# Ranking the second edge list beside the first direction's sums instead of ahead of them, in a graph network with routed experts

## The chip, the cores and the metric

The kernel runs on one core of one Trainium2 chip. The metric is the device time of the whole program in microseconds (us). Three runs of the kernel before gave 3104.58, 3105.09 and 3108.71; the median is 3105.09.

## The reference, cut to what matters

A graph of 6250 nodes with rows of 256 numbers and 100000 edges. The mean of the neighbours' rows is taken over the edges in both directions, and a gated cell and a mixture of six experts (two for each node) follow.

```python
x_ln = layernorm(x)                                        # 6250 x 256
def conv(x, W, b, src, dst):                               # both directions
    agg = segment_sum((x @ W.T + b)[src], dst, 6250)
    return agg / maximum(count(dst), 1)[:, None]
inputs = concat(conv(x_ln, W_in, b_in, src, dst), conv(x_ln, W_out, b_out, dst, src))
gi, gh = inputs @ W_ih.T + b_ih, x_ln @ W_hh.T + b_hh      # 768 wide each
reset, gate = sigmoid(i_r + h_r), sigmoid(i_i + h_i)
x = x + (1 - gate) * x_ln + gate * tanh(i_n + reset * h_n)
x = x + two_best_experts(layernorm(x))                     # three 256 x 256 layers, 6 experts
```

## The kernel before, in words

The edges are unsorted. For the sums of one direction the kernel needs them in order of the receiving node, in tiles of 128 edges (782 tiles, stored as 784), and nodes in buckets of 128 (49 with nodes in them, NB = 50 with an empty one). Each direction has its own list. What follows is written out by hand for each engine's queue; semaphores alone order the engines.

**Ranking** (`positions(d)`, d is the direction). DVE makes for each bucket a one-hot over all 784 columns (L913), TensorE counts them (L1567), a prefix sum and small products give the bases, and then for each bucket TensorE computes the place of each key (L1594, L1595, four products) into a pair of PSUM banks, and DVE merges it into `position` with a predicated copy (L955). In the kernel before two buckets are placed at a time, and four bank pairs are used. Ranking of list one ends with `list_at` (L974); ranking of list two follows at once, with the second half of the layer norm (ACT: `ln_rows`, DVE: `low_rows`, SP: store of the split rows) between its pieces. Ahead of it TensorE folds the convolution weights into the gate weights (`fold_weights`, L1541, L1549) in six banks.

**Sort.** Of list one 480 tiles are sorted by TensorE: for each tile DVE makes a row one-hot times the payload (L986) and a column step (L989), or ACT makes the step for tiles 1 and 3 of each group of four (L619); TensorE adds four products (L1614, `sort_products`) into four banks. 16 buffers hold four groups; `sort_used` frees them. The other 304 tiles are scattered by POOL to DRAM, one indirect DMA each (L397), as soon as `list_at` is there; SP loads them back (L515) after the last one. `decode(0)` on DVE takes differences of the sums, adds the loaded list, and writes `gather_row`, the first 96 columns ahead of the others.

**First direction.** POOL gathers one tile of split rows with each indirect DMA (L436) into a ring of 16 tiles; SP passes the landings on in batches of four tiles (L529). DVE makes the node one-hots of a batch (L1080), and TensorE sums the rows of the bucket (`bucket_sum`, `visit`: four times L1687 and L1688). A batch that reaches into the next bucket is visited twice: 245 visits for 196 batches. Each visit also carries three tiles of the sort of list two (`visit_tiles` on DVE, `visit_step` on ACT, `sort_tile` on TensorE), and in the first 47 buckets there is one more tile for each bucket: 782 in all, about 16 a bucket. At a bucket's start TensorE loads its ends into registers (`bucket_batches`), waits for `evac_done` and clears the banks (L1670). DVE and ACT form the mean (L1103 to L1110, L611), ACT stores it. SP issues the experts' weights when the first indices are decoded (L519 to L522).

**Second direction.** `decode(1)` needs the whole sort of list two; it comes after the last bucket's mean. Then POOL gathers into a ring of 32 tiles, and gates, layer norm and routing run between the sums. The experts come last.

Of the kernel before, what the change touches and what calls it, by code (L numbers as in the profile page):

```python
# [13 lines left out]
F32 = mybir.dt.float32  # L14
F32R = mybir.dt.float32r
F16 = mybir.dt.float16
I32 = mybir.dt.int32
# [6 lines left out]
P = 128  # L24
# [16 lines left out]
VISITS = BATCHES - 1 + NB  # L41
KEY = 256
SORTED_TILES = 480
TILES = -(-EDGES // P)
VISIT_TILES = 3
# [4 lines left out]
PLACE_GROUPS = NB // 2  # L50
GROUPS = COUNT_GROUPS + PLACE_GROUPS
SORT_GROUPS = SORTED_TILES // GROUP
COUNT_LOW = (4, 6, 8, 10, 12)
PLACE_LOW = (1, 3, 5, 7, 9)
# [18 lines left out]
TILES_LIVE = -(-NODES // P)  # L73
MORE = TILES - VISITS * VISIT_TILES
SPLIT_PAIRS = (0, 8, 16, MORE // 2, NB // 2)
SPLIT_WEIGHTS = (0, 1, 2, 2, 2)
# [11 lines left out]
assert TILES_LIVE == NB - 1  # L88
assert MORE == NB - 3 and SORT_GROUPS % SETS == 0 and NB % 4 == 2


def gnn_moe_program(nc, x, edges, w, out, table, lists, means, routed):
    ctx = ExitStack()
    with ctx:
# [41 lines left out]
        def twin_sb(name, shape):  # L136
# [12 lines left out]
        key = carve("sort", [2, NS], I32)  # L149
        scratch = [carve("sort", [NS], I32) for i in range(3)]  # L150
        valid = carve("sort", [NS], F32)
        bucket = carve("sort", [NS], F16)
        prefix = carve("sort", [NS], F32)
        base_digits = carve("sort", [NS], F16)
        bucket_base = sb("bucket_base", [P, 1], F32)
# [26 lines left out]

        gather_row_0 = carve("live", [NS], I32)
        receiver_0 = carve("live", [NS])
        decode_work = [carve("live", [NS], I32) for _ in range(3)]
        assert 4 * (at["live"] - LIVE) >= WIDE_RING * 4 * D
# [58 lines left out]
        assert at["dense"] <= LIVE - sort_words  # L245
# [60 lines left out]
                 "list_at_ready list_zeroed list_in  merged sort_ready sort_used sort_summed column_ready half_ready receivers_ready "  # L306
# [21 lines left out]
        owners = banks[4:6]  # L328

        turned, rz_bank, n_bank, route_bank = banks[0], banks[1], banks[2], banks[3]  # L330
# [14 lines left out]
        def _(pool):  # L345
# [47 lines left out]
            pool.wait_ge(S["list_zeroed"], 12 * 16)  # L393
# [84 lines left out]
        def _(sp):  # L478
# [10 lines left out]

            for q in range(2):  # L490
# [49 lines left out]
        def _(act):  # L540
# [65 lines left out]
            for s_ in range(LN_GROUPS):  # L606
                ln_rows(s_)
# [1381 lines left out]
```

## Time and profile before

| | |
|---|---|
| median of 3 runs | 3105.09 us |
| the profiled execution | 3104.88 us |
| its span (first to last instruction) | 3103.2 us |
| PE / PEld busy | 2490.8 us (80%) / 1530.5 us (49%) |
| DVE / ACT / POOL busy | 1868.6 (60%) / 923.1 (30%) / 2181.1 us (70%) |
| mean granted clock of TensorE | 0.943 |

How to read it: the busy time of an engine is the sum over its instructions, and register, branch and semaphore instructions, as well as the issue of DMAs on SP and ACT, are not in it. PE is TensorE's products, PEld its weight loads. The granted clock is a share of 2.4 GHz. Times stand in us from the span's start. In brackets stands the idle time ahead of an instruction and what ended it; "issue" means that the engine waited for nothing that the profile shows.

### The profile page before, as it was taken

How to read it: one execution, taken by the hardware profiler on the slowest of the kernel's cores; microseconds unless marked ns; L12 is line 12 of the kernel's file. 1: busy time of each engine (PE TensorE's matmuls, PEld its weight loads, DVE VectorE, ACT ScalarE, POOL GpSimd, SP SyncE). 2: the span in 40 equal slices, each digit the busy share in tenths (PEclk: the TensorE clock that was granted, in tenths of full speed). 3: DMA queues.
4: the chain of work that ended last, by engine and by line, in shares of the span. 5: the costliest groups of instructions: out<-in, count | busy, mean ns of one | idle time of the engine just before them, and what ended most of it. 6: DMA issues, size and time to landing. Idle time of an engine off the chain costs nothing. (4 is left out here: it accounts for less than half of the span.)

```text
span 3103.2 us, 66046 instructions
## 1 busy us (share of the span) xinstructions
PE 2490.8 (80%) x14384; PEld 1530.5 (49%) x14385; DVE 1868.6 (60%) x5716; ACT 923.1 (30%) x1582; POOL 2181.1 (70%) x2133
## 2 busy tenths in 40 slices
PE   5658999788887888888885888888878888588895
PEld 2324555444444444444443555555555555377774
DVE  8897777666665655656554766666666766622221
ACT  6225666322222222222221211121111211144443
POOL 0477776477777777777767777777777777267775
PEclk9989999899999999999996999999999999699998
DMA  5130000333333333333333444444444444135553
GB/s 165 51 102 1 0 1 6 124 107 105 108 107 104 106 107 106 100 107 104 106 90 107 129 129 129 129 129 124 126 122 129 129 129 130 42 66 79 81 79 52
DMA packets 177150, 298.22 MB, mean 96 GB/s; under 512 B 50755, under 2 KB 122436, under 8 KB 177094
## 3 DMA queue, kind: packets, MB, share of 16 engines
q0 software_dynamic: 105536, 234.04, 29.2%
q10 hardware_dynamic: 44790, 35.90, 3.6%
q1 hardware_dynamic: 26768, 27.70, 2.8%
q14 instruction: 42, 0.34, 0.0%
q8 instruction: 14, 0.23, 0.0%
HBM read 255.56 MB, written 41.93 MB: 96 GB/s over the span
## 5 line engine op out<-in xcount | busy, mean ns | idle before, releaser
L436 POOL DMA_INDIRECT ring<-split_rows,live x782 | 797.0, 1019 | 286.5 <-issue 236.7
L436 POOL DMA_INDIRECT over<-split_rows,gather_row x782 | 773.1, 989 | 256.7 <-issue 231.7
L1614 PE MATMUL bank<-over,over 128*128 (+1 forms) x5048 | 912.8, 332 | 11.3 <-DVE over L989 5.3
L1614 PEld LDWEIGHTS bank<-over,over 128*128 (+1 forms) x5048 | 490.9, 98 | 366.6 <-issue 135.7
L397 POOL DMA_INDIRECT list<-sort,sort x304 | 318.5, 1048 | 204.5 <-DVE sort L974 106.7
L1687 PE MATMUL bank<-over,dense 128*128 x976 | 284.1, 393 | 160.2 <-SPq L529 83.6
L1687 PE MATMUL bank<-ring,dense 128*128 x980 | 277.0, 384 | 126.6 <-issue 56.5
L1688 PE MATMUL bank<-ones_col,dense 128*128 128x1 f16 x1956 | 326.8, 167 | 0.0
L619 ACT ACTIVATE over<-live,live 128x788 f16 x245 | 222.2, 946 | 289.4 <-PE bank L1614 179.6
L611 ACT ACTIVATE hi_mean<-bank,inv_count 128x256 f32<-128x256 f32 x99 | 47.0, 475 | 772.0 <-DVE inv_count L1107 521.7
L619 ACT ACTIVATE over<-live,sort 128x788 f16<-128x788 f16 x240 | 215.1, 944 | 153.2 <-PE bank L1614 105.1
L1687 PEld LDWEIGHTS bank<-over,dense 128*128 x976 | 96.9, 99 | 319.8 <-issue 235.5
L1687 PEld LDWEIGHTS bank<-ring,dense 128*128 x980 | 95.3, 97 | 310.0 <-issue 223.7
L986 DVE TENSOR_SCALAR over<-iota_cols,live,live 128x128 f16 x782 | 247.5, 346 | 0.7 <-PE bank L1614 0.7
L989 DVE TENSOR_SCALAR over<-iota_cols,live 128x788 f16 x537 | 235.1, 438 | 0.2
L1911 PE MATMUL bank<-over,over 128*128 128x256 f32 x864 | 206.2, 403 | 29.5 <-issue 27.8
L464 POOL DMA_INDIRECT out<-over,dense x108 | 174.7, 1618 | 77.5 <-issue 53.2
L1727 PE MATMUL bank<-dense,dense 128*128 128x256 f32 (+1 forms) x588 | 228.1, 388 | 0.2 <-DVE dense L1193 0.2
L1080 DVE TENSOR_TENSOR dense<-live,node_key 128x512 f32 x245 | 169.1, 690 | 81.1 <-DVE dense L1110 37.2
L1728 PE MATMUL bank<-w_gate_low,dense 128*128 128x256 f32 (+1 forms) x588 | 211.7, 360 | 0.0
L1729 PE MATMUL bank<-dense,dense 128*128 128x256 f32 (+1 forms) x588 | 210.0, 357 | 0.0
L986 DVE TENSOR_SCALAR over<-iota_cols,sort,sort 128x128 f32<-128x128 f16 x480 | 152.9, 341 | 90.1 <-PE bank L1614 89.5
(306 smaller groups left out, 3598.3 us busy)
## 6 DMA issues: line engine op xcount, KB each, us to landing
norm<-in_x SPq DMA_DIRECT2D x20, 640.0 KB, 4.4
ring<-split_rows,live POOLq DMA_INDIRECT x782
over<-split_rows,gather_row POOLq DMA_INDIRECT x782, 3.0
split_rows<-over SPq DMA_DIRECT2D x10, 640.0 KB, 3.4
in_edge_means<-dense ACTq DMA_DIRECT2D x50, 128.0 KB
dense<-in_x ACTq DMA_DIRECT2D x50, 128.0 KB
dense<-in_edge_means ACTq DMA_DIRECT2D x50, 128.0 KB
out<-dense ACTq DMA_DIRECT2D x25, 256.0 KB, 2.5
```

The lines of the kernel that those rows point to most:

```text
L397: g.indirect_dma_start(out=lists[0][:], out_offset=bass.IndirectOffsetOnAxis(ap=list_at[:, t_:t_ + 1], axis=0), in_=payload[:, 0, t_:t_ + ...
L436: g.indirect_dma_start(out=rings[d][:, i % ring_slots[d], :], out_offset=None, in_=table[:], in_offset=bass.IndirectOffsetOnAxis(ap=gather ...
L619: a.activation(out_, iota_half, ACT.Sign, scale=-1.0, bias=slot_of[d][:, bass.ds(t, 1)]).then_inc(S["column_ready"], 1)
L986: ins = e.tensor_scalar(words, iota_cols[:, 0:P], row_of[d][:, bass.ds(t, 1)], pay_word[d][:, bass.ds(t, 1)], ALU.is_equal, ALU.mult)
L989: ins = e.tensor_scalar(slots, iota_cols[:], slot_of[d][:, bass.ds(t, 1)], 2.0, ALU.is_le, ALU.mult)
L1614: ins = t.matmul(bank[h][:, 0:HS + 1], rows_(half), slots(h), start=False, stop=False, skip_group_check=True)
L1687: summed = t.matmul(sums[k][:, :], oh, rows, start=False, stop=False, skip_group_check=True)
L1688: ins = t.matmul(counts[k][:, 0:1], oh, ones_col[:], start=False, stop=False, skip_group_check=True)
L1727: t.matmul(o, a_hi, b_hi, start=first, stop=False, skip_group_check=True)
L1728: t.matmul(o, a_hi, b_lo, start=False, stop=False, skip_group_check=True)
L1729: return t.matmul(o, a_lo, b_hi, start=False, stop=last, skip_group_check=True)
L1911: ins = t.matmul(stream_bank[k][:, m * 2 * P:(m + 1) * 2 * P], w_stage[:, k, n_, c, m * P:m * P + P], right[:, k, c, :], start=(c == 0), s ...
```

## The change

- The ranking is cut into `payloads`, `count_keys`, `slot_counts`, `slot_bases`, `place_keys` and `slots_and_rows`. Keys are placed one at a time in two bank pairs (banks 0 to 3). The fold of the weights comes in two halves in banks 4 to 7: the first after key 25 of list one, the second after its last.
- After the ranking of list one the sort of list one starts: 512 tiles, with the second half of the layer norm and the row scales between its groups; 272 tiles are scattered. Only `payloads(1)` is left of list two ahead of `decode_rows(0)`.
- List two is ranked in the buckets 0 to 7 of the first direction (`rank_bucket`): one chunk ahead of the bucket's sums, one ahead of its last visit.
- It is sorted from bucket 8 on (`sort_bucket`): three groups of four tiles ahead of the sums and two ahead of the last visit, 196 groups, so the last stands in bucket 47. Visits carry no sort tiles.
- The fiftieth, empty bucket is left out of the first direction. `decode(1)` is split: `decode_rows(1)` comes before the mean of the last bucket.
- The expert weights are issued by ACT, after list two is ranked, and no longer by SP.
- Some buffers move; `owners` has banks for each direction.

The core of the diff:

```diff
+BUCKETS = -(-NODES // P)
+VISITS = BATCHES - 1 + BUCKETS
-SORTED_TILES = 480
+SORTED_TILES = 512
-VISIT_TILES = 3
+FIRST_TURNS = 2
+ROW_TURNS = 3
+COUNT_CHUNKS = ((0, 4), (4, 7), (7, 10), (10, 13))
+PLACE_CHUNKS = (0, 5, 10, 14, 19, 23, 28, 32, 37, 41, 46, 50)
+SORT_BUCKET = 8
+BURST = (3, 2)
+TURN = 4
...
 SyncE
-            sp.wait_ge(S["decoded"], 2)
-            sp.dma_start(r_w1, w["r_w1"].rearrange("(c p) n -> p c n", p=P)).then_inc(S["experts_in"], 16)
-            sp.dma_start(e_b3.rearrange("p e d -> p (e d)"), w["e_b3"].to_broadcast([P, NE * D])).then_inc(S["experts_in"], 16)
-            for n, name in enumerate(("e_w1", "e_w2", "e_w3")):
-                sp.dma_start(e_w[n].rearrange("p e c m -> p (e c) m"), w[name].rearrange("e (c p) n -> p (e c) n", p=P)
-                             ).then_inc(S["experts_in"], 16)
...
 ScalarE
+            act.wait_ge(S["ranked"], 1)
+            first_columns(0, FIRST_TURNS)
+            act.wait_ge(S["rows_scaled"], 1)
+            for s_ in range(LN_GROUPS):
+                ln_rows(s_)
+                first_columns(FIRST_TURNS + s_ * ROW_TURNS, FIRST_TURNS + (s_ + 1) * ROW_TURNS)
...
+            def bucket_columns(r, n_, limit=None):
+                first = n_ * sum(BURST)
+                ends = [min(e_, limit or e_) for e_ in (first, first + BURST[0], first + sum(BURST))]
+                later_columns(r, ends[0], ends[1])
+                spill_mean(r * TURN + (SORT_BUCKET + n_ - 1), (n_ + 1) % 2)
+                later_columns(r, ends[1], ends[2])
+            for j in range(SORT_BUCKET - 1):
+                spill_mean(j, j % 2)
+            act.wait_ge(S["ranked"], 2)
+            act.dma_start(r_w1, w["r_w1"].rearrange("(c p) n -> p c n", p=P)).then_inc(S["experts_in"], 16)
+            act.dma_start(e_b3.rearrange("p e d -> p (e d)"), w["e_b3"].to_broadcast([P, NE * D])).then_inc(S["experts_in"], 16)
+            for n, name in enumerate(("e_w1", "e_w2", "e_w3")):
+                act.dma_start(e_w[n].rearrange("p e c m -> p (e c) m"), w[name].rearrange("e (c p) n -> p (e c) n", p=P)
+                              ).then_inc(S["experts_in"], 16)
...
 VectorE
+            def place_keys(d, first, last):
+                for b in range(first, last):
+                    if b + GROUP < NB:
+                        onehot(b + GROUP, (b + GROUP) % 8, iota_bucket)
+                    v.wait_ge(S["place_summed"], d * NB + b + 1)
+                    e.copy_predicated(two(position), two(slot_step[:, onehot_at + b % 8, 0:NS].bitcast(U16)),
+                                      pairs[b % 2][:, :, 0:HS]).then_inc(S["merged"], 1)
+                    v.wait_ge(S["merged"], d * NB + b + 3)
...
+            first_groups(0, FIRST_TURNS)
+            row_scales()
+            for s_ in range(LN_GROUPS):
+                first_groups(FIRST_TURNS + s_ * ROW_TURNS, FIRST_TURNS + (s_ + 1) * ROW_TURNS)
+                low_rows(s_)
+            payloads(1)
+            decode_rows(0)
+            decode_receivers(0)
...
+            def rank_bucket(j, before, after):
+                begun = first_onehots(0, j, j % 2)
+                before()
+                if j:
+                    mean_a(j - 1, (j - 1) % 2, (j - 1) // 2)
+                more_onehots(begun)
+                after()
+            def sort_bucket(r, n_, limit=None):
+                ...
+                begun = first_onehots(0, r * TURN + (SORT_BUCKET + n_), n_ % 2)
+                later_groups(r, ends[0], ends[1])
+                mean_a(r * TURN + (SORT_BUCKET + n_ - 1), (n_ + 1) % 2, r * (TURN // 2) + (SORT_BUCKET + n_ - 1) // 2)
+                more_onehots(begun)
+                later_groups(r, ends[1], ends[2])
...
 TensorE
+            count_keys(0, 0, COUNT_GROUPS)
+            slot_prefix(0)
+            place_keys(0, 0, NB // 2)
+            fold_weights(0)
+            place_keys(0, NB // 2, NB)
+            pe.wait_ge(S["fold_done"], 1)
+            fold_weights(1)
...
-                    if d == 0:
-                        for i in range(VISIT_TILES):
-                            ins = sort_tile(at_ * VISIT_TILES + (past + i), i, at_)
...
                 with pe.If(hi > lo):
                     with pe.Fori(lo, hi) as b:
                         visit(b, True)
+                if between is not None:
+                    between()
                 visit(hi, False)
...
+            def sort_bucket(r, n_, limit=None):
+                ...
+                later_groups(r, ends[0], ends[1])
+                bucket_sum(0, r * TURN + (SORT_BUCKET + n_), n_ % 2, between=lambda: later_groups(r, ends[1], ends[2]))
+            rank_bucket(0, lambda: count_chunk(0), lambda: count_chunk(1))
+            rank_bucket(1, lambda: count_chunk(2), lambda: count_chunk(3))
+            rank_bucket(2, lambda: slot_prefix(1), first_place)
+            for j in range(3, SORT_BUCKET):
+                rank_bucket(j, lambda: place_chunk(2 * j - 5), lambda: place_chunk(2 * j - 4))
```

## Rows read from the trace of the kernel before

**Rows 1.** Windows: stretch and length, busy time (count) by engine, clock, DMA share, GB/s.

```profile
core 0: us, PE busy (x) PEld busy (x) DVE busy (x) ACT busy (x) POOL busy (x), PEclk, DMA share, GB/s
144.00:206.00 62.00, 32.09 (x131) 14.08 (x128) 52.14 (x88) 27.04 (x43) 48.59 (x45) 0.78 0.50 154
206.00:240.00 34.00, 16.59 (x89) 8.13 (x89) 33.17 (x49) 0.00 (x0) 25.93 (x27) 1.00 0.08 20
300.00:560.00 260.00, 260.00 (x1548) 151.09 (x1547) 184.37 (x581) 173.42 (x194) 176.53 (x170) 1.00 0.02 2
```

**Rows 2.** Lines L397 and L436: shortest/median/longest ns, first and last start; POOL's wait.

```profile
L397 POOL DMA_INDIRECT list<-sort,sort x304: 954/961/1877, 114.4 to 529.8; - x152
...
L436 POOL DMA_INDIRECT ring<-split_rows,live x782: 942/947/5559, 579.3 to 1613.1; - x196
L436 POOL DMA_INDIRECT over<-split_rows,gather_row x782: 940/946/1479, 1633.1 to 2644.6; - x196
...
  PE bank L1687: 7.3, 24
```

**Rows 3.** The list's load: its issue (timeline), its landing (DMA view), the first decode instruction.

```profile
531.97 0.33 SPq L515 DMA_DIRECT2D sort<-list  x1
...
sort<-list SPq DMA_DIRECT2D x1, 392.0 KB, 3.1
...
576.28 0.26 DVE L1032 TENSOR_SCALAR live<-bank 128x96 f32<-128x96 f32 x1 [8.02 <-PEq L1655]
```

**Rows 4.** DVE's timeline while it places list one: start, duration, instruction.

```profile
101.06 0.76 DVE L913 TENSOR_SCALAR over<-sort,iota_bucket 128x784 f16<-128x784 f16 x2
101.74 2.08 DVE L955 COPY_PREDICATED sort<-over,bank 128x784 f32<-128x784 uint16 x2
103.85 0.76 DVE L913 TENSOR_SCALAR over<-sort,iota_bucket 128x784 f16<-128x784 f16 x2
```

**Rows 5.** TensorE's timeline in the fold of the weights.

```profile
111.75 6.16 PE L1541 MATMUL bank<-ring,b_conv 128*2 128x512 f32 x14
117.85 10.59 PE L1549 MATMUL bank<-ring 128*128 128x512 f32 x32
```

**Rows 6.** DVE's timeline from the end of ranking two into the sort.

```profile
246.84 0.57 DVE L970 CAST sort<-sort 128x784 int32<-128x784 f32 x1
...
250.25 0.35 DVE L986 TENSOR_SCALAR over<-iota_cols,sort,sort 128x128 f32<-128x128 f16 x1 [0.49 <-DVE live L978]
```

**Rows 7.** Line L1614 (251 to 576 us) and line L619, as in rows 2.

```profile
L1614 PE MATMUL bank<-over,over x1920: 327/330/535, 251.0 to 575.8; 128*128 128x393 f16 x192
...
L619 ACT ACTIVATE over<-live,sort x240: 935/938/953, 247.3 to 566.5; 128x788 f16<-128x788 f16 x120
```

**Rows 8.** Timeline at a bucket's boundary, and the clears around a late bucket.

```profile
1006.73 0.16 PE L1704 MATMUL bank<-ones_col,zeros 128*128 128x1 f16 x1
...
1009.58 0.39 PE L1687 MATMUL bank<-ring,dense 128*128 x1 [0.34 <-issue]
1009.64 0.69 DVE L1080 TENSOR_TENSOR dense<-live,node_key 128x512 f32 x1 [1.04 <-issue]
...
1608.66 0.38 PE L1670 MATMUL bank<-zeros 128*128 128x512 f16 x1
...
1623.85 0.39 PE L1670 MATMUL bank<-zeros 128*128 128x512 f16 x1 [0.97 <-issue]
```

**Rows 9.** TensorE's timeline: visits in a row, second direction.

```profile
2023.87 0.39 PE L1687 MATMUL bank<-over,dense 128*128 x1 [0.50 <-issue]
...
2025.48 0.39 PE L1687 MATMUL bank<-over,dense 128*128 x1 [0.50 <-issue]
```

**Rows 10.** Waits of TensorE, 620 to 1600 us: us in total, times, longest.

```profile
PE bank L1687 <- SPq L529: 51.5, 64, 5.6
PE bank L1687 <- issue: 49.4, 128, 0.5
```

**Rows 11.** SP's issue of the three large expert weights, timeline.

```profile
586.25 10.44 SPq L522 DMA_DIRECT2D dense<-in_e_w  x3
```

More of the change, by code:

```diff
@@ L154, in gnn_moe_program @@
         base_digits = carve("sort", [NS], F16)
+        key = carve("sort", [2, NS], I32)
+        valid = carve("sort", [NS], F32)
         bucket_base = sb("bucket_base", [P, 1], F32)
@@ L658, in _, with later_columns @@
-            bucket_steps(0, 0, True, False)
-            for n_ in range(4):
-                with act.Fori(SPLIT_PAIRS[n_], min(SPLIT_PAIRS[n_ + 1], NB // 2 - 1)) as r:
-                    for k in (1, 0):
-                        bucket_steps(r * 2 + (2 - k), k, n_ < 3)
-                if n_ == 0:
+            def later_columns(r, first, last):
+                for g in range(first, last):
+                    act.wait_ge(S["sort_used"], r * (sum(BURST) * TURN) + (SORT_GROUPS + g + 1))
+                    act.sem_inc(S["turn"], 1)
+                    for i in ACT_TILES:
+                        slot_steps(1, r * (sum(BURST) * TURN * GROUP) + (g * GROUP + i),
+                                   slot_step[:, g % SETS * GROUP + i, :])
@@ new lines, in _ @@
+            act.dma_start(r_w1, w["r_w1"].rearrange("(c p) n -> p c n", p=P)).then_inc(S["experts_in"], 16)
[3 more added lines that the diff above has]
+                              ).then_inc(S["experts_in"], 16)
+            for part in range(3):
+                with act.Fori(part * TURNS // 3, (part + 1) * TURNS // 3) as r:
+                    for n_ in range(TURN):
+                        bucket_columns(r, n_)
+                if part == 0:
@@ L664, in _ @@
                     act.wait_ge(S["experts_in"], 5 * 16)
                     act.wait_ge(S["bias_clear"], 1)
-                for hi_, lo_, raw in weights[SPLIT_WEIGHTS[n_]:SPLIT_WEIGHTS[n_ + 1]]:
+                if part < 2:
+                    hi_, lo_, raw = weights[part]
                     a.copy(hi_, raw).then_inc(S["high_ready"], 1)
-            bucket_steps(NB - 1, 1, False)
-            spill_mean(NB - 1, 1)
+            left = LATER_GROUPS - TURNS * TURN * sum(BURST)
+            for n_ in range(TURN):
+                bucket_columns(TURNS, n_, left)
@@ L1562, in _ @@
                              skip_group_check=True)
-                def count_buckets(buckets, buffers, ready):
-                    for b, k in zip(buckets, buffers):
-                        pe.wait_ge(S["onehot_ready"], ready + k)
-                        for h in range(2):
-                            ins = t.matmul(banks[h][:, 0:HS], pick_row[:, bass.ds(b + (P - NB), P)],
-                                           slot_step[:, onehot_at + k, h * HS:h * HS + HS], start=False, stop=False,
-                                           skip_group_check=True)
-                    ins.then_inc(S["onehot_used"], 1)
@@ L1584, in _, with place_keys @@
                                    lower_bucket[:, 0:HALF], start=True, stop=True)
                 ins.then_inc(S["slot_prefix_ready"], 1)
-                pe.wait_ge(S["base_ready"], d + 1)
-                if d == 0:
-                    pe.wait_ge(S["spread_ready"], 4)
-                def place_bucket(b, k, pair, ready):
-                    pe.wait_ge(S["onehot_ready"], ready)
+            def place_keys(d, first, last):
+                for b in range(first, last):
+                    pe.wait_ge(S["onehot_ready"], d * 2 * NB + NB + b + 1)
+                    pe.wait_ge(S["merged"], d * NB + b + 1)
```

438 lines of the change are left out of this document (207 added, 231 removed).

## The prediction, made before the changed kernel was run

> **What bounds the kernel now.** I read the page's time slices first, then windows by stage, then single instructions where one stage hands over to the next. The profiled execution took 3104.88 us, its span is 3103.2, so 1.7 us lie around the span; it stands 0.2 us under the median of the runs. The sum below is made against the span. The reader is to see four stages.
>
> Until 579.3 us the path is a row of three: the ranking of list one, the ranking of list two, the sort of list one. The first scatter starts at 114.4, the first sort one-hot at 250.3, the first gather at 579.3 [rows 2, 3, 6]. Beside it POOL scatters from 114.4 to 529.8 and then waits, so the scatters are covered [rows 2]. In the sort TensorE has no gap: 260.00 busy in 260 us, DVE 184, ACT 173 [rows 1].
>
> Both gather stages go at POOL's pace: 781 intervals from 579.3 to 1613.1 are 1.324 us each [rows 2], of which a bucket of 16 tiles takes 21.2 us. TensorE stands close behind. In the stretch 620 to 1600 it waited only 51.5 us for landed rows, 64 times [rows 10], and part of that would be sequencer time without a wait: at 0.39 us each, the mean of its 128 issue gaps [rows 10], 25 us. What is left is some 27 of 980 us: TensorE needs about 20.6 us for a bucket that POOL delivers in 21.2. That is the number on which this forecast turns.
>
> From the last gather of the first direction to the first of the second lie 20.0 us [rows 2]; after that come 1470.1 us to the end (3103.2 less 1633.1), which the change does not touch but for index constants.
>
> **Front: list two leaves it.** The ranking of list two stood between 114 and 250. Without it the sort starts after list one is ranked, and the scatters are next to be late. Ranking one: the places go through two bank pairs instead of four, one bucket at a time. DVE's cadence was 2.79 us for two (101.06 to 103.85) [rows 4], 1.40 a key; four products at 0.167 us fit beside one merge, so nothing is lost. But half of the folded weights now stands in TensorE's queue after key 25. The fold took 6.16 and 10.59 us [rows 5]; its first half has two thirds of the first and half of the second, 9.4 us, of which DVE can hide one key, so I add 8. POOL starts at 122.4. There are 272 scatters instead of 304, at (529.8 − 114.4)/303 = 1.371 us: the last one starts 371.5 later, at 493.9. From the last scatter to the load of the list was 2.2 us, its landing 3.1 [rows 3], and from the first decode instruction to the first gather 3.0 (576.28 to 579.3) [rows 2, 3]: the first gather comes at 502.2, and with 0.5 for two semaphores 502.7.
>
> The sort must fit under that. TensorE ends its places near 117, does the other half of the fold (7.3) and clears by 126; 128 groups at 2.71 us (1920 products, 120 groups, from 251.0 to 576.1) [rows 7] end at 473. That leaves 20 us of cover for the layer-norm rows and the row scales, which go in between, on engines with a third of their time free [rows 1]. Without that cover each microsecond would count. The front gains 579.3 − 502.7 = 76.6 us. Bounds: 55 if the fold runs twice as slow and the layer-norm blocks stall the sort, 85 if the fold costs nothing.
>
> **Ranking in buckets 0 to 7.** DVE did list two in the front in pieces that it now does beside the gathers. A place chunk stands in TensorE's queue between visits, and starts on neither engine before the visits ahead of it are done, so chunks and visits add up. Buckets 3 to 7 have nine keys each: 9 × 1.40 = 12.6, four products before the first merge 0.8, DVE's register loads and key for the next bucket 2.2 (I take TensorE's, below), mean and next one-hot 2.9 (1006.73 to 1009.64) [rows 8], three visits at 1.61 and one of 0.97 [rows 9], 5.8: 24.3, rounded to 24 against POOL's 21.2. The ring holds 16 tiles and covers no standing deficit. Buckets 0 to 2 have short chunks and stay at POOL's pace: visit 12 ends at 12 × 5.30 + 3 + 1 = 68 us after the first gather. Five buckets bring 188, the last chunk 194, the last conversion of places 3.4 more (246.84 to 250.25) [rows 6], 198.
>
> Then ACT issues the expert weights, which SP did before. On SP the three large ones alone took 10.4 us [rows 11]. Queued behind them on ACT are the columns of every second tile of the first group, and TensorE waits for these. With both small ones 11.3, and a column of 0.95 [rows 7]: the first burst starts at 210. Bounds: 185 (chunks hidden, issues of 0.5 us) and 235 (TensorE at its lower clock beside the chunks, below).
>
> Does POOL slow down while DVE ranks beside it? From 206 to 240 DVE ranked 33.17 of 34 us and POOL issued 27 scatters [rows 1], 1.26 us each, less than the 1.371 of all, so the sum has no such term. Were POOL held for the 100 one-hots of 0.38 and 50 merges of 1.04 us [rows 4], 90 us would come on top of its own 170 for these buckets: 260 instead of 210, which is rival 5. The Trainium skill would have it so: "SBUF — State Buffer", section "Who interferes with whom", lets a vector operation on the shared port pair block GpSimd, and its section "SBUF: two separate sides" adds that DMA descriptors are then not written. The stretch from 206 to 240 does not agree.
>
> **Burst buckets, the large term.** Before, a bucket had 16 sort tiles in TensorE's queue; now 39 buckets (8 to 46) have 20. The same work is done in fewer buckets. For one bucket: five visits of four pairs, 0.97 each, 4.85; 20 tiles of four products at 0.167, 13.3; boundary with register loads, clears and first visit's gap 2.18 (1006.73 to 1009.58 less one tile, 0.67) [rows 8]; four sequencer gaps before visits. Such a gap is 0.64 after a visit (starts 1.61 apart, 0.97 of products) [rows 9] and 0.5 after sort products. All at 0.51: 22.4 and the split's own gap 0.5, 22.9; with 0.64 for the three back-to-back ones, 23.3. The formula is tried on a bucket of before that waited for no rows, four visits and twelve tiles: 3.88 + 8.0 + 1.53 + 1.8 = 15.2; from clear to clear it took 1623.85 − 1608.66 = 15.19 [rows 8]. I take 23.1. POOL's 21.2 is then no longer the bound: TensorE is, and POOL waits 1.9 us in each bucket for a free slot. DVE has five groups of 1.9 (184.37 busy in 96 groups of the sort) [rows 1], five one-hots of 0.7 [rows 8] and some 4 around them, 17; ACT ten columns of 0.95 [rows 7] and the mean, 11: both hidden. 39 × 23.1 = 900.9. Low end 21.2 (all sequencer time hidden behind the longer bursts), high end 23.8.
>
> After them one group (2.7), boundary and first visit (3.2), then the last 4.5 batches of gathers, 23.8 us at POOL's pace. The second direction's indices are decoded meanwhile, as the sort ended earlier, so the 20 us handover goes.
>
> **Sum.** First gather to first gather of the second direction: 210 + 900.9 + 5.9 + 23.8 = 1140.6, against 1633.1 − 579.3 = 1053.8: 86.8 later. Front: 76.6 sooner. Span 3103.2 + 10.2 = 3113.4, plus 1.7 around it and 0.2 to the median, 3115 us.
>
> **The rivals.**
> 1. POOL stays the bound in the bursts (faster). TensorE would have to hide its sequencer gaps: bursts have fixed buffers, so there are fewer register operations ahead of each tile. For it: in the sort, with the same fixed form, TensorE has no gap at all [rows 1]. Against it: gaps stand before visits and at boundaries, whose form stays. At 21.2 a bucket 39 × 1.9 = 74 us less: 3041; at half of that, 3078. It decides from 22.8 us a bucket down, where the sum equals the time before.
> 2. Ranking is dearer than 24 us a bucket (slower still). TensorE is about half busy there, and the granted clock was 0.78 from 144 to 206, when it waited for layer-norm blocks in between, but 1.00 from 206 to 240 with 16.59 busy of 34 [rows 1]. At the lower clock, 1.2 GHz, a place (1.33 us) no longer hides wholly and a visit costs 0.9 more, some 5 us in each of five buckets: 3140. It decides if the granted clock in buckets 3 to 7 reads well under 1.00.
> 3. The front gains less, since the sort with layer-norm work between ends after 495: 3130.
> 4. ACT's issues are cheap and chunks overlap the visits: burst start near 190, 3095.
> 5. POOL is held up beside the ranking, against the 27 scatters in 34 us [rows 1]: 50 us later, 3165.
>
> **How the numbers follow.** The forecast (bursts bound by TensorE near 23.1) has 0.42, rival 1 0.28, rival 2 0.13, rivals 3 and 4 0.07 each, rival 5 0.03. Within 0.2% (about 6 us, what a measurement can tell from no change) lie 0.10 of the forecast, half of rival 4 and 0.03 of rival 3: 0.17. Faster: rival 1, half of rival 4 and the low tail of the forecast, 0.36. Slower: 0.47. The range goes from 3045, near the foot of rival 1, to 3150, above rival 2; the likeliest case alone spans 3098 to 3132.
>
> **What would show each step.** First gather at 502 (495 to 520), last scatter near 494, sort ended by 480; merges 1.40 us apart with one hole of 8 us; buckets 3 to 7 24 us apart; 11 us of weight issues on ACT with TensorE idle behind them; clears 23.1 us apart from bucket 8 on, with POOL waiting for TensorE in each, where before it had 24 such waits in all [rows 2]; no hole between the two gather streams. Clears at 21.2 apart with TensorE waiting for rows would prove the main step wrong; a first gather after 520 the front.

## The result and the profile after

The changed kernel took 3079.71 us (median of 4, 3078.39 to 3082.32) against 3105.57 for the kernel before on the same chip: a ratio of 0.9916, 95% interval 0.9899 to 0.9933. The forecast was 3115, slower; it came out 35 us below that and 26 below the kernel before, faster. The measured time lies inside the stated range of 3045 to 3150, but on the other side of the time before. The profiled execution's span is 3078.4 us against 3103.2, 24.8 less.

The same lines as [rows 2], of the kernel after: shortest/median/longest ns, first and last start, and below them what GpSimd (POOL in the rows; DVE is VectorE, ACT is ScalarE, PE is TensorE) waited for in the gathers (us, times).

```profile
L401 POOL DMA_INDIRECT list<-sort,sort x272: 954/970/1414, 122.1 to 493.9; - x136
...
L440 POOL DMA_INDIRECT ring<-split_rows,live x782: 940/948/4817, 502.4 to 1610.2; - x196
L440 POOL DMA_INDIRECT over<-split_rows,gather_row x782: 942/946/1411, 1611.5 to 2620.4; - x196
...
  PE bank L1714: 54.5, 35
  DVE live L1047: 7.5, 1
```

The account follows from these starts. First gather: 502.4 for 579.3, 76.9 sooner. First gather to last gather of the first direction: 1107.8 for 1033.8, 74.0 longer. Last gather to the next direction's first: 1.3 for 20.0, 18.7 shorter. The rest: 1466.9 for 1470.1. Together −24.8. So the ranking and the sort, moved beside the gathers, gave back nearly all that the front had won, and the handover is most of what is left.

Of the 74.0 us, the groups by line (busy us, mean ns, idle time ahead) give 29.7 to longer gathers, before and after:

```profile
L436 POOL DMA_INDIRECT ring<-split_rows,live x782 | 797.0, 1019 | 286.5 <-issue 236.7
L440 POOL DMA_INDIRECT ring<-split_rows,live x782 | 826.7, 1057 | 289.6 <-issue 233.1
```

Waits for TensorE took 47.8 (49.0 for 1.2), and 3.6 came back in issue gaps. Where TensorE stood is in the windows, columns as in [rows 1], of the kernel after:

```profile
742.00:1580.00 838.00, 744.81 (x4637) 401.27 (x4636) 506.87 (x1507) 350.62 (x415) 650.86 (x608) 0.95 0.36 102
```

in its waits from 720 to 1560 us (us in total, times, longest),

```profile
PE bank L1714 <- SPq L528: 70.5, 32, 7.1
...
POOL ring L440 <- PE bank L1714: 24.0, 9, 19.3
...
PE bank L1714 <- issue: 14.4, 37, 0.5
```

in the same window of the kernel before,

```profile
742.00:1580.00 838.00, 686.48 (x4249) 350.46 (x4246) 502.04 (x1470) 202.30 (x239) 645.16 (x634) 0.99 0.37 105
```

and in a line of its waits from 620 to 1600 us that belongs beside [rows 10]:

```profile
PE bank L1670 <- issue: 53.3, 44, 1.5
```

Before, TensorE lost 49.4 us in 128 gaps ahead of visits and 53.3 in 44 at boundaries, 102.7 of 980 us, without a wait that the profile shows. After, the first kind is 14.4 of 840 us and the second has no row; in the same 840 us the kernel before has 40.9 and 46.4. That is the answer to the forecast. One bucket of the kernel after, TensorE's timeline from clear to clear, shows how:

```profile
1035.16 0.38 PE L1697 MATMUL bank<-zeros 128*128 128x512 f16 x1
1035.38 0.17 PE L1699 MATMUL bank<-ones_col,zeros 128*128 128x1 f16 x1
1035.40 0.38 PE L1714 MATMUL bank<-ring,dense 128*128 x1
...
1036.38 0.39 PE L1714 MATMUL bank<-ring,dense 128*128 x1
...
1037.98 0.39 PE L1714 MATMUL bank<-ring,dense 128*128 x1 [0.49 <-issue]
...
1039.55 0.39 PE L1714 MATMUL bank<-ring,dense 128*128 x1 [0.45 <-issue]
...
1040.52 5.54 PE L1639 MATMUL bank<-over,over 128*128 128x393 f16 x32
...
1045.90 0.38 PE L1714 MATMUL bank<-ring,dense 128*128 x1
...
1046.89 8.23 PE L1639 MATMUL bank<-over,over 128*128 128x393 f16 x48
1054.96 0.38 PE L1697 MATMUL bank<-zeros 128*128 128x512 f16 x1
1055.20 0.38 PE L1714 MATMUL bank<-ring,dense 128*128 x1
```

Behind a burst there is no gap: the clear follows it, the first visit follows the clear 0.24 us later, the second follows the first. The two clears shown are 19.80 us apart. Only the third and fourth visit show 0.49 and 0.45 us. Where the rows have landed the distance is 19.6 to 20.0, not 23.1. The 39 buckets from 726.84 to 1586.74 took 22.05 each, and GpSimd sets them: 608 gathers stand in the 838 us of the window above, one in 1.378 us, 16 of them in 22.05. In the kernel before it was 634, one in 1.322.

### The profile page after: what moved, and what is told of

It reads as the page before. It is cut to its first block and busy times, and to the rows that moved or that the text cites. A ratio compares the mean times of both kernels' runs of the same rounds, so it can differ in the third digit from the quotient of the medians.

```text
span 3078.4 us, 60616 instructions
## 1 busy us (share of the span) xinstructions
PE 2517.5 (82%) x14509; PEld 1551.9 (50%) x14510; DVE 1835.3 (60%) x5615; ACT 1051.7 (34%) x1744; POOL 2172.0 (71%) x2101
## 3 DMA queue, kind: packets, MB, share of 16 engines
q0 software_dynamic: 104512, 234.02, 29.7%
## 5 line engine op out<-in xcount | busy, mean ns | idle before, releaser
L440 POOL DMA_INDIRECT ring<-split_rows,live x782 | 826.7, 1057 | 289.6 <-issue 233.1
L1639 PE MATMUL bank<-over,over 128*128 128x393 f16 x5184 | 910.8, 336 | 14.0 <-DVE over L997 7.1
L1639 PEld LDWEIGHTS bank<-over,over 128*128 128x128 f16 x5184 | 509.4, 99 | 393.9 <-issue 31.9
L614 ACT ACTIVATE over<-live,live 128x788 f16<-128x788 f16 x392 | 342.8, 941 | 421.7 <-PE bank L1639 343.9
L401 POOL DMA_INDIRECT list<-sort,sort x272 | 282.9, 1040 | 204.7 <-DVE sort L978 114.8
L1714 PE MATMUL bank<-ring,dense 128*128 x976 | 293.7, 409 | 139.0 <-SPq L528 91.2
L994 DVE TENSOR_SCALAR over<-iota_cols,live,live 128x128 f32<-128x128 f16 x784 | 245.1, 345 | 144.6 <-PE bank L1639 144.6
L606 ACT ACTIVATE hi_mean<-bank,inv_count 128x256 f32<-128x256 f32 x98 | 46.4, 473 | 609.2 <-DVE inv_count L1117 363.5
L614 ACT ACTIVATE over<-live,sort 128x788 f16<-128x788 f16 x256 | 226.3, 942 | 69.7 <-PE bank L1639 68.5
L994 DVE TENSOR_SCALAR over<-iota_cols,sort,sort 128x128 f32<-128x128 f16 x512 | 163.1, 342 | 83.4 <-PE bank L1639 82.6
L1962 PEld LDWEIGHTS bank<-over,over 128*128 128x128 f32 x864 | 174.4, 203 | 59.3 <-issue 33.1
```

The lines of the kernel that those rows point to most:

```text
L401: g.indirect_dma_start(out=lists[0][:], out_offset=bass.IndirectOffsetOnAxis(ap=list_at[:, t_:t_ + 1], axis=0), in_=payload[:, 0, t_:t_ + ...
L440: g.indirect_dma_start(out=rings[d][:, i % ring_slots[d], :], out_offset=None, in_=table[:], in_offset=bass.IndirectOffsetOnAxis(ap=gather ...
L614: a.activation(out_, iota_half, ACT.Sign, scale=-1.0, bias=slot_of[d][:, bass.ds(t, 1)]).then_inc(S["column_ready"], 1)
L994: ins = e.tensor_scalar(words, iota_cols[:, 0:P], row_of[d][:, bass.ds(t, 1)], pay_word[d][:, bass.ds(t, 1)], ALU.is_equal, ALU.mult)
L1639: ins = t.matmul(bank[h][:, 0:HS + 1], rows_(half), slots(h), start=False, stop=False, skip_group_check=True)
L1714: summed = t.matmul(sums[k][:, :], oh, rows, start=False, stop=False, skip_group_check=True)
```

## Experiments

**Is it the fixed form of the burst, or its place?** The first edit addressed the bursts' operands by the loop's register (all code here is shortened):

```
-  ins = sort_products(lambda half: row_digit[:, buf, half, :], ...
+  buf = (r * 80 + g * GROUP) % SORT_BUFS + i
+  ins = sort_products(lambda half: row_digit[:, bass.ds(buf, 1), half, :]..., 
```

> In the bursts of the second sort TensorE's two operands are addressed with a buffer number computed from the loop's register, as the kernel before had it, while the order of the work stays that of the kernel after. Theory A (fixed buffers let TensorE's sequencer run ahead, so that the gaps of the register loads vanish behind the bursts): the shortest distance between two clears of the sums rises from 19.6 us to 22 or more, the 39 burst buckets go from 22.05 to 23 us each, and the time to 3110 to 3125 us. Theory B (the gaps of the kernel before were waits for rows or one-hots and the sequencer costs nothing either way): the distance stays within 0.3 us of 19.7, the time within 4 us of 3079.7.

3081.01 us (3078.23 to 3089.47), shortest distance between clears inside the stream 19.5. It tells nothing of the two theories: since 80 is a multiple of 16, the buffer number doesn't depend on the register, and the addresses were folded back into constants. It serves as a repeat, 1.3 us away. The next one hangs the number on a loaded value:

```
+  zero[:] = [pe.value_load(first_batch[0:1, 0, 0:1], ...)]      # once a bucket, holds 0
...
+  at_buf = (zero[0] + buf) % SORT_BUFS
-  lambda h: slot_step[:, buf, h * HS:h * HS + HS + 1]
+  lambda h: slot_step[:, bass.ds(at_buf, 1), h * HS:h * HS + HS + 1]...
```

> As the experiment with register buffers, whose addresses the compiler had folded back into constants: here the buffer number hangs on a value that TensorE loads into a register once a bucket, so two address instructions stand ahead of each sorted tile's products on its queue, 488 in all, and one register load more per bucket. Theory A (sequencer work costs TensorE time wherever it stands): the shortest distance between clears rises from 19.6 to 22 us or more (20 tiles at 0.1 to 0.2 us and a load), the buckets to 23 and more, the time to 3100 to 3130 us. Theory B (TensorE's queue holds work ahead, and the sequencer runs ahead of a burst whatever its form): distance 19.6 to 20.2, time within 6 us of 3080. Theory B would leave the run of products behind the burst's start, the order of the work and not the fixed form, as what took the gaps away.

3082.68 us (3080.33 to 3085.67), shortest distances 19.55 and 19.68. Theory A as tested falls: two address instructions per tile and one more register load per bucket cost TensorE nothing that shows inside bursts. But the run puts back the addresses of one operand only, and the kernel before had both by register. Nor is queued work enough by itself. In the kernel before,

```profile
1010.55 2.19 PE L1614 MATMUL bank<-over,over 128*128 x12
1013.18 0.39 PE L1687 MATMUL bank<-ring,dense 128*128 x1 [0.45 <-issue]
```

a gap stood behind a visit and twelve sort products, 3.2 us of work without a gap, and so from visit to visit. Visits start 3.60 us apart there (1009.58 to 1013.18): 0.97 and twelve times 0.167 are products, and 0.6 are left over, the same as between visits without a sort [rows 9]. A visit's products thus gave TensorE's sequencer (its register, branch and semaphore instructions, which the rows don't show) no lead; bursts of 32 or 48 do. Whether that is their length, or the rest of the addressing that they lack, no run here separates.

**The place of the burst.** All five groups between the visits, none ahead of the boundary, `BURST = (0, 5)`:

> All five groups of a bucket stand between its visits and none ahead of its boundary, so that TensorE runs from the last visit of a bucket straight into the register loads, clears and first visit of the next. Theory S (a burst ahead of the boundary is what hides the register loads): a gap of about 1.5 to 2 us comes back at each boundary, the shortest distance between clears rises from 19.6 to 21 to 21.6, and the buckets go from 22.05 to 22.5 to 23.5: 3095 to 3135 us. Rival (the loads are run ahead of anyway, since the wait for rows is longer than they are): no gap that is not a wait for rows, the distance stays under 20.2 and the time within 8 us of 3080; a single longer burst of 13.3 us may still hold rows up in the ring of 16 tiles, which would show as GpSimd's waits for TensorE above 49 us.

3120.67 us (3116.63 to 3121.48), ratio 1.0036 [1.0021, 1.0052], slower than before the change. Buckets of 23.25 us; time and bucket are as theory S said. Its reason is not. This kernel's waits, 720 to 1560 us:

```profile
PE bank L1714 <- DVE dense L1093: 90.6, 34, 3.1
...
POOL ring L440 <- PE bank L1714: 30.6, 36, 3.0
...
PE bank L1714 <- issue: 13.6, 33, 0.4
```

TensorE's timeline at a boundary:

```profile
1013.81 0.38 PE L1697 MATMUL bank<-zeros 128*128 128x512 f16 x1
...
1014.05 0.38 PE L1714 MATMUL bank<-ring,dense 128*128 x1
...
1017.85 0.39 PE L1714 MATMUL bank<-ring,dense 128*128 x1 [2.70 <-DVE dense L1093]
```

VectorE's at the same place:

```profile
1014.10 0.16 DVE L1113 TENSOR_SCALAR has_edge<-bank 128x1 f32 x1 [7.83 <-PE bank L1727]
...
1016.57 3.06 DVE L1093 TENSOR_TENSOR dense<-live,node_key 128x512 f32 x4 [0.94 <-DVE dense L1120]
```

The clear and the first visit still stand without a gap, because the burst ends one visit earlier and the register loads were done under it. What came into the open is VectorE's chain: the bucket's sum closes, VectorE makes the mean (1014.10 on) and only then the further one-hots of the next bucket (1016.57), for which TensorE waits 2.7 us in nearly each bucket, 90.6 in all. The burst at the boundary covers this chain.

That is one of two reasons. The other is in GpSimd's gathers:

```profile
L440 POOL DMA_INDIRECT ring<-split_rows,live x782 | 855.1, 1093 | 293.5 <-issue 223.4
742.00:1580.00 838.00, 726.40 (x4433) 385.85 (x4432) 481.97 (x1446) 334.27 (x400) 644.22 (x578) 0.94 0.34 97
```

They took 28.4 us more than in the kernel after, with VectorE's sort steps now in one run of five groups. At 644.22 us for 578 and 0.30 between two, GpSimd alone would need 1.42 us each, 22.7 a bucket, without any wait for TensorE; in the kernel after the same sum gives 22.0. So by this estimate 0.7 of the 1.2 us that a bucket grew would have come without the chain.

The opposite, all five groups ahead of the boundary, `BURST = (5, 0)`:

> All five groups of a bucket stand ahead of its boundary and none between its visits. Theory M (what took the gap away is that the burst at the boundary covers the chain from the closed sum over the mean to the next one-hots on VectorE; the second burst only covers one visit's 0.5 us): the shortest distance between clears is 19.6 to 20.3 us, and the time within 10 us of 3080, against 3120.7 with no burst at the boundary. Rival (it is the splitting in two that counts, since a burst of 13.3 us holds rows up in the ring): GpSimd waits for TensorE in each bucket, buckets of 22.8 us and more, 3105 us and above.

3248.63 us (3245.82 to 3251.29). The rival holds, and far beyond its number: buckets of 26.41 us. TensorE's timeline in this kernel,

```profile
1006.49 15.54 PE L1639 MATMUL bank<-over,over 128*128 128x393 f16 x80
```

GpSimd's beside it,

```profile
1016.38 0.95 POOL L440 DMA_INDIRECT ring<-split_rows,live  x1 [0.30 <-issue]
1023.48 0.94 POOL L440 DMA_INDIRECT ring<-split_rows,live  x1 [6.15 <-PE bank L1714]
```

and its wait in all from 720 to 1560 us:

```profile
POOL ring L440 <- PE bank L1714: 185.2, 32, 24.4
```

80 products take 15.54 us here; at 0.167 each it would be 13.4, and the granted clock was 0.89 from 742 to 1580 us, for 0.95 in the kernel after, so a part of the burst ran at the lower of the two levels. In it no slot comes free, and by the code the last visit ahead of the burst frees none either (its batch is shared with the next bucket), so GpSimd has 12 of the 16 slots, runs dry and stands still for 6.15 us; its rows then come late for TensorE (142.4 us of waits for landed rows). How much of the 26.41 us is the ring and how much the clock, no run separates. TensorE's waits for VectorE's one-hots have no row here, as the burst at the boundary covers that chain. Both halves of the split are needed, for two different reasons: the front one for VectorE's chain, the second so that neither outlasts the ring.

**What lengthens the gathers.** I matched each gather from 760 to 1560 us with the VectorE instructions that ran in its first 0.95 us. Kernel after: beside none 0.95 us (110 gathers), beside the 32-bit words only 0.95 (9), beside the 16-bit columns and words 1.093 (209, 84 of them over 1.1), beside node one-hots only 1.108 (93, 44 over 1.1), beside all three 1.32 (42). Kernel before: beside columns and words 1.014 (107, 10 over), beside node one-hots only 0.95 (26, none over), but beside all three 1.10 (174, 71 over) and beside columns only 1.13 (25). So gathers were lengthened there too; over all of the stretch from 742 to 1580 us they took 1.02 for 1.07. The kernel before makes more column steps (437 for 376 in that stretch), but in short runs between visits. To see whether the column steps are a cause, ScalarE takes the columns of the second sort:

```
+LATER_ACT = (1, 2, 3)          # and (0, 1, 2, 3)
-  for i in ACT_TILES:          # ScalarE, TensorE's waits, VectorE's condition alike
+  for i in LATER_ACT:
```

> In the second sort ScalarE makes three of each four tiles' columns instead of two, VectorE one instead of two (some 190 of its 434 ns column steps beside the gathers become 941 ns steps of ScalarE). Theory P (VectorE's 16-bit column steps beside them lengthen GpSimd's gathers): the mean of a gather between 742 and 1580 us falls by a third to a half of what it stands above the 0.95 us of an undisturbed one, and the time falls by 10 to 20 us to 3060 to 3070. Rival (the lengthening comes from the DMA traffic, from TensorE or from the 32-bit word steps): the gathers stay at 1.05 to 1.06 us on the mean and the time within 4 us of 3079.7. ScalarE's load in a bucket goes from 9.9 to 14.6 us of 22, below the bound.

> In the second sort ScalarE makes all columns, VectorE only the words. Theory P as for three of four: the gathers fall twice as far, towards 0.95 to 0.98 us, but ScalarE's load in a bucket is 20 x 0.941 + 0.5 = 19.3 us of 22 with its wait for the mean beside it, so it can become the bound: 3040 to 3075 us if it keeps up, 3085 or more if it doesn't. Rival: gathers unchanged at 1.05 to 1.06 us, and the time 3078 or above.

With three: 3046.21 us (3044.61 to 3048.19), ratio 0.9801; with four: 3042.90 (3040.09 to 3046.54), 0.9794 [0.9778, 0.9810]; the ranges of the two overlap. The gathers' line with four:

```profile
L441 POOL DMA_INDIRECT ring<-split_rows,live x782: 942/946/4816, 501.6 to 1567.3; - x196
```

Mean 1.010 with three and 1.002 with four, for 1.057; the stream ends 43 us sooner. Theory P holds, with more gain at three than the 10 to 20 us that I gave it. Beside words only 152 gathers now took 0.971, none over 1.1; those still long stand beside the node one-hots (113, 1.098), which no run moved, so there it stays a match and not a shown cause. ScalarE was busy 664.5 of 838 us and did not become the bound.

**Was it so before the change?** A like edit in the kernel before, two of three columns on ScalarE:

```
-  slot_steps(1, at_ * VISIT_TILES + (past + 1), ...)
+  for i in (1, 2):
+      slot_steps(1, at_ * VISIT_TILES + (past + i), ...)
```

> The kernel before the change with one edit: in each visit ScalarE makes two of the three tiles' columns for list two instead of one. If VectorE's column steps lengthened the gathers of the kernel before as well, their mean falls from 1.019 to about 0.98 us and the time by 15 to 30 us to 3077 to 3092, unless TensorE, which stood 0.6 us a bucket behind GpSimd, takes up the rest: 3093 to 3100. If only the long bursts of the change made VectorE's steps harmful: gathers 1.01 to 1.02, time within 4 us of 3107.

Gathers of 0.983 us, 28 us less in all, as expected; and 3103.76 us (3097.10 to 3108.17, 10 runs), ratio 0.9993 [0.9983, 1.0002]: nothing, where I had expected 3093 to 3100 if TensorE took up the rest. Its waits from 620 to 1600 us:

```profile
POOL ring L436 <- issue: 214.8, 705, 0.3
...
PE bank L1688 <- issue: 71.6, 180, 0.6
...
PE bank L1671 <- issue: 58.2, 46, 1.5
...
POOL ring L436 <- PE bank L1688: 36.8, 37, 2.4
```

TensorE's gaps alone are 129.8 of 980 us, and GpSimd, now quicker, waits for it 37 times: TensorE sets the pace of this kernel. But the edit did not leave TensorE as it was. Its busy time from 620 to 1600 us rose from 804.8 to 827.9 for as many products, and from clear to clear the kernel before has buckets of 20.35 us between 612 and 860 us where this one has none under 20.9. The edit puts one more wait for ScalarE's columns into each visit on TensorE's queue, so part of the gathers' gain may have gone there; how level the two engines stood before is not shown. After the change TensorE needs 19.6 us a bucket, GpSimd's gathers decide, and a like edit is worth 33 to 37 us.

**Single steps.** The weights' loads apart, one behind each of the first burst buckets:

```
+  for n_ in range(TURN):
+      bucket_columns(0, n_)
+      expert_weights(n_)
```

> ScalarE issues the five loads of the experts' weights one by one behind the first four burst buckets instead of all at once after the ranking. Theory: the 9.23 us that the three big issues took in one go held up the first columns, then TensorE's first tile, then a batch of rows, and GpSimd's 19.33 us wait at 728 us came of it; with them apart that wait goes, and the kernel ends 10 to 17 us earlier: 3063 to 3070 us. Rival: TensorE at half clock in this stretch (0.78 granted) is behind anyway, and the wait only moves into the next buckets: 3077 to 3081 us.

3076.33 us (3074.77 to 3082.09): between the two expectations, and not separable from the kernel after. In the kernel after, the five issues and the first columns on ScalarE's timeline were

```profile
705.85 0.40 ACTq L658 DMA_DIRECT2D dense<-in_r_w  x1
706.28 0.49 ACTq L659 DMA_DIRECT2D dense<-in_e_b  x1
706.80 9.23 ACTq L661 DMA_DIRECT2D dense<-in_e_w  x3
716.40 1.79 ACT L614 ACTIVATE over<-live,live 128x788 f16<-128x788 f16 x2 [27.54 <-issue]
```

with, on GpSimd's,

```profile
728.46 1.33 POOL L440 DMA_INDIRECT ring<-split_rows,live  x1 [19.33 <-PE bank L1714]
```

and apart, the first of the large ones:

```profile
736.05 0.39 ACTq L664 DMA_DIRECT2D dense<-in_e_w  x1
```

The clear of bucket 8 came at 721.08 instead of 726.84, but GpSimd still waited 10.6 us once (25.8 in four waits between 640 and 800, for 32.6). I put the stall mostly down to the ranking buckets, which run 24 to 25.7 us against GpSimd's pace, and less to the issues; no run parts the two.

The fold behind all places:

```
-  place_keys(0, 0, NB // 2);  fold_weights(0);  place_keys(0, NB // 2, NB);  fold_weights(1)
+  place_keys(0, 0, NB);  fold_weights(0);  clear_sort();  fold_weights(1)
```

> TensorE makes all 50 places of list one before either half of the folded weights, and the halves after the last place and after the clear. Theory: the fold's first half held up the merges by some 7.5 us, so the first scatter goes from 122.1 to 114.5 to 115.5, the last scatter and the first gather come as much earlier (486.5 and 495), since the sort that the fold now delays by up to 11 us ended 23 us ahead of the last scatter; the kernel ends 6 to 8 us earlier, 3072 to 3074 us. Rival: GpSimd or the sort takes it back (a sort that ends after the list, or the ring): 3078 to 3082 us.

3075.24 us (3072.57 to 3080.14), a little short of the theory's figure; the range overlaps that of the kernel after, so the step is read from the traces. Its lines:

```profile
L401 POOL DMA_INDIRECT list<-sort,sort x272: 957/973/1421, 114.5 to 485.2; - x136
...
L440 POOL DMA_INDIRECT ring<-split_rows,live x782: 945/949/4817, 493.7 to 1606.2; - x196
```

The first gather is 8.7 us earlier, the last 4.0. The step at the front is as said; about half of it goes in the stream.

The decode of the second direction behind the last mean, as it stood before the change:

> The decode of the second direction's indices stands behind the mean of the last bucket, as in the kernel before, instead of ahead of it. Theory: the handover's 1.3 us between the two gather streams depends on it; the last mean waits for the last bucket's visit, some 7 us behind the last gather (about 1617), and the decode's first part of 3.0 us comes behind it, so the hole between the streams grows from 1.3 to 10 to 14 us and the time to 3086 to 3093 us. Rival (what follows the second stream's start is bound by other work than its gathers): 3078 to 3083 us in spite of the hole.

3088.92 us (3086.98 to 3093.88), 9.2 above the kernel after. GpSimd's timeline there:

```profile
1614.76 0.94 POOL L440 DMA_INDIRECT ring<-split_rows,live  x1 [0.30 <-issue]
1625.52 0.95 POOL L440 DMA_INDIRECT over<-split_rows,gather_row  x1 [9.82 <-DVE gather_row L1047]
```

The hole is 10.8 us for 1.3, and the 9.5 more are about what the time lost. About half of the handover's 18.7 us came from the order of the decode; the rest I put down to a sort that had ended, without a run for it.

**Joined.** Four columns on ScalarE, loads apart, fold late:

> All columns of the second sort on ScalarE, the weights' loads one by one behind the first four burst buckets, and the fold after the places. If the three gains add (36.8, 3.4 and about 7 us against 3079.7): 3031 to 3035 us. If the earlier start of the gathers only adds waits further on: 3038 to 3043 us, as with the columns alone.

3028.59 us (3021.42 to 3034.92), ratio to the kernel before 0.9751 [0.9728, 0.9773]: 51 us below the kernel after, the best of all, and 2 below the 3031 to 3035 that stood for gains that add. The profiled execution is the fastest of the four. Its gathers:

```profile
L441 POOL DMA_INDIRECT ring<-split_rows,live x782: 943/949/4820, 493.8 to 1551.7; - x196
L441 POOL DMA_INDIRECT over<-split_rows,gather_row x782: 942/949/1393, 1552.9 to 2563.1; - x196
```

Its wait for TensorE between 720 and 1560 us:

```profile
POOL ring L441 <- PE bank L1721: 7.8, 9, 3.1
```

**The same rule on the first list.** On top of it, three of four columns of the first sort on ScalarE in every second group:

> The joined kernel, and in the first list's sort ScalarE makes three of four columns in every second group too (64 column steps fewer on VectorE beside the 272 scatters). Theory P carried over: the scatters, 1.043 us each on the mean against 0.95 undisturbed, fall to about 1.02, the list is scattered 5 to 6 us earlier and the kernel ends 3 to 6 us earlier than the joined one's 3028.6: 3023 to 3026. Rival: the sort becomes the later of the two, since ScalarE has 70 us to spare there and gets 60 more with the layer norm's rows beside it; first gather at or after 495, and 3028 to 3040 us.

3034.59 us (3032.46 to 3039.41): no gain, and within the joined kernel's range up to 3034.92, so a loss is not shown either. The scatters grew, from 1.043 to 1.074 us each on the mean, and the last of them moved from 485.4 to 493.7. Nine of them did it, with 1.86 to 2.93 us, each beside one of the ten blocks of layer norm, 32 us apart; the other 263 fell to 1.029, so for them the rule did carry over. VectorE's timeline,

```profile
338.17 1.48 DVE L903 TENSOR_TENSOR over<-over,over 128x1280 f16<-128x1280 f32 x1
```

and GpSimd's:

```profile
338.04 2.45 POOL L404 DMA_INDIRECT list<-sort,sort  x1 [0.30 <-issue]
```

In the joined kernel the same instruction (1.49 us, ten times) met the scatters at another moment, and none took over 1.42. The traces of the two kernels show which moment it must meet. In eight of the nine the scatter ended 0.83 us behind the subtraction's end, as if held up until then: six times the subtraction had begun 0.13 us behind the scatter's start, and twice the scatter some 0.45 us into the subtraction. Where it began 0.03 us behind the scatter's start, nine times in the joined kernel, or 0.19, once here, the scatter took 0.96 or 0.95. So a tenth of a microsecond in VectorE's phase decides, and that fewer column steps shifted it is the likely reading; no run tests it.

## Why the prediction was wrong

**The failed step is the burst bucket on TensorE, 23.1 us.** It was summed from 18.4 us of products and clears and 4.7 of gaps: a boundary gap, four gaps ahead of visits and one for the split. The products were right. The bucket shown took 19.80, 1.4 above them; two gaps of 0.49 and 0.45 us are left in it, and fewer on the mean (14.4 us in 38 buckets). Gaps had been counted by kind of instruction (so much ahead of each visit, so much at each boundary), from rows in which TensorE had short runs or bare visits ahead of them. I read them as sequencer time that a long enough run hides; a burst of 32 to 48 products puts 5 to 8 us of work ahead of it. Whether the length does it or the fixed addresses help stays open, as said above. The formula had been tried on a bucket of before, with twelve tiles and short runs, so the trial could not show this. Nor was the trial strict: it used 1.53 and 1.8 us for boundary and gaps, and with the formula's own 2.18 for the boundary it gives 15.6 and not 15.2, against 15.19 measured. The rival that named the mechanism (rival 1) had 0.28; what spoke for it, a sort without any gap in [rows 1], it put down to the fixed buffers, and the loaded-buffer run shows that half of the register addressing can come back without a cost. Rival 1 at half its effect was put at 3078; that the time came out there is chance, as TensorE's gaps went nearly whole and GpSimd's slower gathers took the gain back.

In the same terms as the prediction's sum: first gather 502.4 for 502.7; ranking until the first burst 215.0 for 210 (the first sorted tile stands at 710.47, the run of the others at 717.41, when ScalarE's first column was there); 39 buckets 859.9 for 900.9; from there to the second direction 34.2 for 29.7; after it 1466.9 for 1470.1. −0.3 + 5.0 − 41.0 + 4.5 − 3.2 = −35.0, from 3113.4 to 3078.4.

**GpSimd's pace, 21.2 us, was mis-sized too.** It was carried over from the kernel before and was 22.05, because VectorE's steps lengthen the gathers more in long runs: moving the columns to ScalarE shows the steps, and the run of five groups (1.093 us a gather for 1.057) goes with the length. The prediction weighed this for the ranking alone, from scatters between 206 and 240 us, and dismissed it; for the bursts it was not asked. The Trainium skill, "SBUF — State Buffer", section "Who interferes with whom", says that a VectorE instruction in a two-port mode and GpSimd shut each other out: whichever issues first has the shared ports for its whole instruction. The column steps agree in kind (0.434 us for 788 16-bit results, and gathers of 1.09 beside them), though on the mean by 0.14 us and not by a whole step; the words and the ranking don't show it. With the measured 22.05 in place of 21.2, rival 1's 3041 becomes 3074.

**What held.** The front: 122.1, 493.9 and 502.4 for 122.4, 493.9 and 502.7; the list was what VectorE waited for, 27.14 us, so the sort had the cover it needed (28 for 20). Ranking buckets 3 to 6 of 24.06, 25.68, 24.97 and 24.24 for 24, at a granted clock of 0.78 between 502 and 686 us, the condition of rival 2, while they stood 0.7 and not 5 us a bucket above the sum. ScalarE's issues 10.1 for 11.3. No hole between the streams. "Clears at 21.2 apart with TensorE waiting for rows" had been named as what would prove the main step wrong; clears came 22.05 apart, with 70.5 us of waits for landed rows.

## What to carry to other kernels

Gaps in which an engine waits for nothing that the profile shows are not a price per instruction: here they stayed behind twelve products and vanished behind 32 to 48, so ask how long the run ahead of them will be. When two engines stand close, an edit that eases one can show nothing until the other is eased as well, so try it again after each change. A burst has two limits, the chain that it must cover and the ring that it must not outlast; and long runs of VectorE's 16-bit steps beside GpSimd's gathers belong on ScalarE if that has room.

## What the runs showed of the hardware

- A gather takes 0.95 us undisturbed. Beside 128x128 32-bit one-hots it took 0.95 (9) and 0.97 (152 with all columns on ScalarE); beside runs of 128x788 16-bit column steps with such one-hots 1.09 on the mean and up to 1.40.
- Long ones stand beside two-operand instructions too: 1.11 us beside runs of 128x512 node one-hots (0.95 beside single ones in the kernel before), and a scatter of 2.45 us beside a 1.48 us subtraction of 128x1280. Begun 0.13 us behind the scatter's start it held the scatter up until 0.83 us behind its own end; begun 0.03 or 0.19 us behind it, not at all (0.96 and 0.95 us).
- Three issues of large weight loads in a row held ScalarE's queue for 9.23 us; issued apart, each of the three took 0.39.
- Two address instructions for each of 20 tiles a bucket and an extra register load cost TensorE nothing measurable in bursts (shortest buckets of 19.55 for 19.6 us; 3082.68 for 3079.71, ranges of 3080.3 to 3085.7 and 3078.4 to 3082.3).
